# Idle matmuls of the last third halved in a fused embedding, attention and feed-forward kernel

### What is the reference?

```python
h = tok(x)                                   # 16 images, 49 patches each, product with Wp (192 x 768)
h = concatenate([h, txt(x_txt)], axis=1)     # 77 text tokens: T = 126 tokens x 16, 192 wide
h = h + attn(layernorm(h), ...)              # fc1, bottleneck, gelu, 5x5 neighborhood attention (4 heads), fc2
h = h + ffn(layernorm(h), w1, b1, w2, b2)

def ffn(x, w1, b1, w2, b2):
    cs = 2.0 ** round_ln(abs(x).max((0, 1)) ** 0.5 / abs(w1).max(0) ** 0.5)
    xq = fq_act_asym(x / cs)                              # 8 bits, one scale for the whole tensor
    h = gelu(einsum(xq, fq_weight(w1 * cs)) + b1)         # 192 -> 768
    hq = fq_act_sym(h)                                    # scale: max of all of abs(h)
    return fq_act_asym(einsum(hq, fq_weight(w2)) + b2)    # 768 -> 192, scale: min and max of all of it
```

### What does the change do?

Three tuples of counts are halved, the odd ones rounded down, and one count of 1 stays. The matmuls taken away are the last ones of each `keep_clock`; nothing else of the program is touched, and `WARM_B` and `WARM_D` stay.

```diff
 WARM_B = (9, 0, 2)
 WARM_D = (3, 2)
-WARM_E = (2, 2, 3)
-WARM_F = (10, 9, 1)
-WARM_G = (16, 9, 6)
+WARM_E = (1, 1, 1)
+WARM_F = (5, 4, 1)
+WARM_G = (8, 4, 3)
```

### Where does the old version spend its time?

One profiled execution on the slowest core, in us unless ns is written; L12 is line 12 of the kernel. 1 busy time (PEld: TensorE's weight loads), 2 busy tenths in 40 slices (PEclk: granted clock), 3 DMA queues, 4 the chain that ended last, 5 costly groups with the idle time before them and its releaser, 6 DMA issues.

```text
span 141.1 us, 3487 instructions
## 1 busy us (share of the span) xinstructions
PE 118.7 (84%) x1197; PEld 88.9 (63%) x1197; DVE 114.1 (81%) x442; ACT 87.7 (62%) x253; POOL 62.9 (45%) x101
## 2 busy tenths in 40 slices
PE   6999998899998999989999888997969969893100
PEld 6789897455776666647776767885324768792000
DVE  3057778769999888896999878989999978688891
ACT  4001233785558999988999949541999909800380
POOL 5012185103802549999795765009980006910000
PEclk9999999999999999999999999999999999999755
DMA  4699999000000000000000000000000000000057
GB/s 117 257 344 404 273 236 283 12 0 0 2 5 0 7 0 2 5 0 5 0 9 0 0 5 0 0 7 0 0 0 0 0 0 5 0 0 0 0 195 244
DMA packets 4468, 8.52 MB, mean 60 GB/s; under 512 B 507, under 2 KB 2651, under 8 KB 4452
## 3 DMA queue, kind: packets, MB, share of 16 engines
q1 hardware_dynamic: 4308, 7.73, 17.5%
q10 hardware_dynamic: 144, 0.59, 1.3%
HBM read 6.77 MB, written 1.55 MB: 59 GB/s over the span
## 4 chain that ended last, share of the span: by engine, by line
DVE 34%; PE 29%; ACT 16%; POOL 10%; issue 7%; ACTq 1%; POOLq 1%; DVEq 0%
DVE hmaxs L1291 8%; ACT arena_b L921 7%; PE PS L600 5%; POOL arena_b L486 4%; PE PS L684 3%; PE PS L586 3%; PE PS L855 3%; PE PS L677 3%; ACT arena_e L928 2%; POOL xln L493 2%; DVE arena_a L1131 2%; PE PS L670 2%; ACT arena_a L985 2%; DVE bn L1019 2%; DVE ymins L1335 2%
## 5 line engine op out<-in xcount | busy, mean ns | idle before, releaser
L921 ACT ACTIVATE arena_b<-arena_a,negmax 128x128 f32<-128x128 f32 x64 | 25.0, 396 | 1.9 <-DVE negmax L1131 1.7
L486 POOL TENSOR_TENSOR arena_b<-arena_b,rden 128x512 f32<-128x512 f32 x16 | 16.6, 1038 | 12.2 <-DVE rden L1143 12.1
L586 PE MATMUL PS<-ones 128*128 128x128 f32 x136 | 19.5, 298 | 1.4 <-POOL spread L434 1.1
L586 PEld LDWEIGHTS PS<-ones 128*128 128x128 f32 x136 | 17.9, 210 | 2.2 <-POOL spread L434 1.1
L1131 DVE CUSTOM_DVE_ANT_0 arena_a<-PS,arena_g 128x128 f32<-128x128 f32 x64 | 14.7, 285 | 3.7 <-PE PS L717 3.1
L985 ACT ACTIVATE arena_a<-PS,w_sb,gscale 128x512 f32<-128x512 f32 (+3 forms) x15 | 13.9, 1026 | 2.5 <-PE PS L825 2.5
L600 PE MATMUL PS<-wp_sb,arena_a 128*128 128x192 f32 (+1 forms) x84 | 15.0, 333 | 0.0
L600 PEld LDWEIGHTS PS<-wp_sb,arena_a 128*128 128x128 f32 (+1 forms) x84 | 12.8, 178 | 1.4 <-issue 0.9
L1291 DVE TENSOR_REDUCE hmaxs<-arena_a 128x1 f32<-128x1024 f32 (+5 forms) x9 | 13.4, 1541 | 0.1
L532 POOL TENSOR_SCALAR arena_h<-arena_c,xsc,xs 96x512 f16<-96x512 f32 (+1 forms) x5 | 10.3, 2071 | 6.9 <-DVE xs L1262 6.9
L882 ACT ACTIVATE std<-mv,eps_ln 128x1 f32<-128x1 f32 (+2 forms) x8 | 2.4, 294 | 17.1 <-DVE mv L1021 17.1
(11 more groups left out here) (210 smaller groups left out, 268.7 us busy)
## 6 DMA issues: line engine op xcount, KB each, us to landing
arena_a<-in_patches SPq DMA_DIRECT2D x6, 384.0 KB, 8.6
out<-arena_c SPq DMA_DIRECT2D x4, 288.0 KB, 2.3
w_sb<-in_w SPq DMA_DIRECT2D x1, 579.0 KB, 17.8
wp_sb<-in_wp ACTq DMA_DIRECT2D x1, 576.0 KB, 4.4
arena_f<-in_w SPq DMA_DIRECT2D x1, 576.0 KB, 13.7
arena_g<-in_w1t SPq DMA_DIRECT2D x1, 576.0 KB, 15.7
hid_sb<-in_hid SPq DMA_DIRECT2D x1, 545.5 KB, 8.9
arena_b<-in_ids SPq DMA_DIRECT2D x1, 385.0 KB, 11.9
```

The lines of the kernel that those rows point to most:

```text
L486: pool.tensor_tensor(prob[:, i % 3, :, :], prob[:, i % 3, :, :], rden[:, i % 2, :].rearrange("p (n a) -> p n a", a=1).to_broadcast([128, 4 ...
L586: pe.matmul(PS[:, bank, 0:128], ones[:, :], ones[:, :], start=True, stop=True)
L921: act.activation(prob[:, i % 3, n, :], biased[:, i % 2, n, :], ACT.Exp, bias=negmax[:, i % 2, n:n + 1], scale=-1.0, accum_out=sums[:, i % ...
```

### How long did it take before?

| what | value |
|---|---|
| median time | 142.74 us |
| profiled execution: its time, its span | 142.93 us, 141.1 us |
| TensorE busy, share of the span | 118.7 us, 84% |
| VectorE busy | 114.1 us, 81% |
| ScalarE busy | 87.7 us, 62% |
| GpSimd busy | 62.9 us, 45% |
| all matmuls of `keep_clock` (68, in 136 passes) | 19.5 us |
| mean granted TensorE clock | 0.969 |

### What was predicted before the run?

VectorE's chains of constants and its maxima, not the idle matmuls, were taken to set the end where the change acts. The likeliest case summed 142.7 + 1.5 = 144.2 us, range 142.4 to 147.0 us.

### Faster or slower?

New time over old: 1.0067, so slower.

The changed kernel takes 143.57 us (median of 30 timed executions, 143.07 to 144.61) against 142.84 us for the kernel before, timed beside it (29 executions, 142.22 to 143.44). The ratio is 1.0067 with a 95% interval of 1.0049 to 1.0085: slower by 0.5 to 0.9%, so within 2%, and inside the range that was forecast. One later execution, of a kernel with only the counts in the constants of x halved, had a mean granted clock of 0.741 and took 157.38 us; it and its profile are left out.

A forecast was written before the change was run, and what follows sets the result against it.

The forecast's parts named there:

- The removed matmuls are off the path, the gain is 0.0 to 0.2 us: Where the counts are halved: TensorE finishes its idle matmuls and then waits, so taking half away gains only 0.0 to 0.2 us.
- A fall between the two products is likely, at 0.65; cost likeliest 1.5 us: Between the two feed-forward products: the granted clock falls from full to half, chance about 0.65, cost 0.5 to 2.5 us.
- the first 24 matmuls: Second feed-forward product, issued ahead of the bias: about 2 us grows to up to 4 us, some 1.5 us showing.
- A quick return of the clock: Between the two products: the clock soon being full again would make the matmuls' delay behind the bias less; no size given.
- the broadcast of the maximum: Between the two products: at half clock, the broadcast of the hidden maximum takes 0.46 us more.
- The second gap of 1.2 us: Behind the broadcast of the hidden maximum: about 1.2 us of work, then another idle gap of 1.2 us.
- A fall in the constants of x has a chance of 0.35 and costs 2.5 to 3.5 us: Constants of x: clock falls, chance 0.35, doubling line 811's 1.55 us and slowing the first product's start, 2.5 to 3.5 us.
- The slower broadcast: Constants of x: a fall would double the 1.55 us of line 811, the broadcast of the reciprocals of w1, on the path.
- The sum: Whole kernel, likeliest case: 142.7 us plus 1.5 us for a fall between the two products, 144.2 us.

### Why was the prediction right in its direction and range, and where it was wrong?

**The main cause.** The kernel is slower because TensorE, with 27 of its 68 idle matmuls gone, waits long enough at two places for its granted clock to fall from 2.4 to 1.2 GHz, and the short broadcasts that VectorE then waits for run at half speed. Between the two feed-forward products this happens in every execution: with those counts alone halved, all ten had a mean clock of 0.939 to 0.959 (0.963 to 0.971 before) and the ratio was 1.0026. In the constants of x it happens in some: with those alone halved, five of nine had the fall, and they took 0.87 us more than the other four; the ratio was 1.0037. The two add up to about the measured 1.0067.

**"The removed matmuls are off the path, the gain is 0.0 to 0.2 us": right.** Halving only the block behind the broadcast of the hidden maximum, where the clock held, gave 0.9996 (0.9972 to 1.0019), and the second product started 2.29 us after the broadcast, as before (2.30). With the counts in the attention's tail and in the constants of x halved, the six of ten executions that kept their clock took 143.08 us in the mean; the kernel before took 142.92 us in the mean beside them.

**"A fall between the two products is likely, at 0.65; cost likeliest 1.5 us": right in kind, wrong in size.** The fall came in all 30 executions, as their mean clocks show, but in the profiled one it cost 0.31 us, and with these counts alone halved the medians differ by 0.31 us. The mis-sized term is the second product. The prediction let the first 24 matmuls of it take up to 4 us at half speed and 1.5 us of that show (with the 0.46 us of the broadcast that makes about 2.0 us; the prediction took 1.5 as likeliest). Its 24 matmuls began 0.40 us later than before, took 2.51 us instead of 2.15 because the clock was back at 118.9 us, and ended when GpSimd's split bias arrived, which had become 0.42 us later too. A quick return of the clock was named in the prediction as what would make the cost less; that the bias waits for the same broadcast and moves with it, it did not reckon with. Only the broadcast of the maximum was on the path: 0.77 us instead of 0.46, which is 0.31 us where 0.46 us was forecast. The second gap of 1.2 us, behind the broadcast, did not come: the idle matmuls that stayed there took 1.92 us at half speed and filled it. A large cost does appear in another kernel: with only the first block halved, the nine idle matmuls behind the broadcast ran at half speed for 4.05 us in the profiled execution and held the product up; it took 144.65 us, and the median of ten was 143.89 us. With that second block halved as well the price stayed small; the prediction saw in it only one more gap.

**"A fall in the constants of x has a chance of 0.35 and costs 2.5 to 3.5 us": it comes, and the size was too large.** The 0.35 was the chance that the kernel has such a fall, and not a share of its executions; that 10 of 30 have it is a coincidence with that figure. These 10 stand apart at 144.44 us in the mean, 1.05 us above the group at 143.40 us, at a clock of about 0.934 instead of 0.956. No execution with only the counts between the products halved came there. The slower broadcast is real: with the blocks left out altogether, the broadcast of the reciprocals of w1 took 2.87 us instead of 1.55, the first gelu came 2.67 us late in the profiled execution, and the kernel took 145.02 us in the median. With half of the blocks the loss is 0.9 to 1.05 us. No execution of that kind was profiled, so which of the broadcasts then run at half is open.

**The sum.** 144.2 us was forecast, as a fall between the products alone; measured are 143.57 us, the median over a fall of 0.3 us in every execution and one of about 1 us in a third of them. The forecast slowdown of about 1.5 us is twice the measured 0.73 us, and it came as near as that in part by luck: the cost between the products was forecast about five times too large, and the fall in the constants of x, which was no term of the sum, made up for part of it. The unexplained rest is small: the four executions at 143.81 to 144.07 us have a longer half-speed stretch by their clock, which was also seen once in ten with the counts between the products alone halved.

Before the broadcast of the hidden maximum the clock fell at another moment in each of three profiles: 2.85 us after TensorE's last work in the changed kernel, about 2.6 us after it (from 112.48 to 115.05 us) with only the counts between the products halved, and about 2.2 us after it (from 112.21 to 114.38 us) with only the first of these blocks halved. The Trainium skill, "TensorE: Matmul & The Clock Gate", Part 1, says that the monitor which sets the clock watches activity in a window that runs freely and isn't reset by the start of a kernel, so that a transition lands at another point from run to run. These moments fit it, and so does it that the same program lost its clock in the constants of x in 10 of 30 executions, and in four of ten and five of nine with two kernels that halve these counts; no run here shows the window itself.

### What carries over to other kernels?

In these runs an idle matmul that ended ahead of a wait cost nothing and its removal gained nothing; what it was worth is the time that the broadcast or product behind the wait would lose at half speed, and only where that was on the chain. Look at what stands between a fall and the next thing that others wait for: idle matmuls issued there run at half speed too and can hold up the real work (4.05 us instead of 2.17 here), so fill the gap before a critical broadcast, and not only the one behind it. A single profile can miss a fall that comes in a third of the executions (that of the changed kernel did): read the mean clock of every execution.

### What did the runs show of the hardware?

- One gap could be enough to lose the clock. In the profiled execution of the change it fell 2.85 us after TensorE's last work (at 112.61 us); with the blocks in the constants of x left out it fell near 91.5 us, about 2.1 us after the last work, which ended at 89.37 us. With those blocks halved, gaps of 1.98 and 2.17 us with about 2.1 us of broadcasts and idle matmuls between them lost it in some executions and kept it in others.
- Several gaps in a row lost it too. At the end of the kernel before, the clock held through a gap of 2.24 us; TensorE did 0.71 us of work from 128.0 us until the clock fell near 132.3 us, so in 4.3 us (the prediction said about 4.5), and the fall came 1.3 us after this work.
- The mean clock alone doesn't give the time: one execution of the kernel before had 0.917 and took 143.28 us, no more than its others.
